# The first casting loads wait for another tile of x, and two small loads are issued later

## The edit

Pool's wait ahead of its first loads goes from tile 1 of the first quarter of x to tile 0. The load of `scalec` moves from the head of SyncE's queue, ahead of x, to just before the load of `w_proj`. The load of `vin` moves on ScalarE's queue from ahead of the three bias loads to behind them.

```diff
@@ sync_program
             def load_wp():
 
                 e.wait_ge(xn_ready, 8)
+                e.dma_start(out=scalec[:, :], in_=sc_d).then_inc(scale_in, 16)
                 e.dma_start(out=wpn, in_=wp_d).then_inc(wpx_in, 16)
...
-            e.dma_start(out=scalec[:, :], in_=sc_d).then_inc(scale_in, 16)
             for jt in range(4):
                 load_first(0, jt)
             load_wp()
@@ pool_program
-            e.wait_ge(x_in[0][1], 16)
+            e.wait_ge(x_in[0][0], 16)
             for jt in (0, 1, 2):
                 load_first(1, jt)
             load_ws(0)
@@ scalar_program
             e.dma_start(out=ident[:, :], in_=id_d).then_inc(id_in, 16)
-            e.dma_start(out=vin[:, :, :], in_=vi_d).then_inc(vin_in, 16)
             e.wait_ge(g_step, 3)
             for row in (0, 64, 96):
                 e.dma_start(out=brow[row:row + 1, 0, :], in_=bb_d).then_inc(bias_in, 16)
+            e.dma_start(out=vin[:, :, :], in_=vi_d).then_inc(vin_in, 16)
```

More of the change, by code:

```diff
@@ L201, in xslot, with xn2, turned2 @@
             return (xs[:, SLOT2[q]] if q < 2 else xthird if q == 2 else xlast)[:, jt, :]
-        def ring(n):
-            return n % 3
+        def xn2(n):
+            return xn[:, n % 3, :]
+        def turned2(n):
+            return tr[n % 3], 16 * (n // 3 + 1)
         def scaled(i):
@@ L247, in turn @@
                     out=xnT[:, q % 2, :, 128 * jt:128 * (jt + 1)],
-                    in_=xn[:, ring(n), :]).then_inc(tr[ring(n)], 16)
+                    in_=xn2(n)).then_inc(turned2(n)[0], 16)
             def store(q, jt):
@@ L457, in ffn @@
                              bias3[:, 512 * c:512 * (c + 1)], start=True, stop=False)
-                e.wait_ge(tr[ring(n)], 16 * (n // 3 + 1))
+                e.wait_ge(*turned2(n))
                 for c in range(2):
@@ L638, in moments @@
                 if n >= 3:
-                    e.wait_ge(tr[ring(n)], 16 * (n // 3))
-                e.activation(xn[:, ring(n), :], xslot(q, jt), AF.Square,
+                    e.wait_ge(*turned2(n - 3))
+                e.activation(xn2(n), xslot(q, jt), AF.Square,
                              bias=nm[:, n:n + 1],
@@ L648, in apply2 @@
                                   scale=r2[:, n:n + 1]))
-                e.activation(xn[:, ring(n), :], xslot(q, jt), AF.Identity,
+                e.activation(xn2(n), xslot(q, jt), AF.Identity,
                              bias=nb[:, n:n + 1],
```

## The program it belongs to

```python
# x: (8, 2048, 1024) float32, one batch element per core
def attn(x):
    residual = x
    xn = rms_norm(x)
    M = (xn @ W_m.T).reshape(B, T, 256, 2, 2)
    M = M / jnp.maximum(jnp.sqrt(jnp.sum(jnp.square(M), axis=(-2, -1), keepdims=True)), 1e-06)
    S = parallel_prefix_matmul(M)          # running product of 2x2 matrices over T
    h = jnp.matmul(S, v_vec[None, None]).squeeze(-1).reshape(B, T, 512)
    return residual + out_scale * (h @ W_proj.T)

def ffn(x):
    return jnp.tanh(x @ weight @ aux_weight1 @ aux_weight2 + bias)

x = x + attn(layernorm(x))
x = x + ffn(layernorm(x))
```

## Baseline

| what | before |
|---|---|
| time, median of 3 runs (lowest to highest) | 265.08 us (263.94 to 265.66) |
| time of the profiled execution | 264.31 us |
| its span on the slowest core, core 1 | 262.8 us |
| spans of the eight cores | 259.2 to 262.8 us |
| busy on core 1: TensorE matmul / VectorE / ScalarE / GpSimd | 218.6 / 200.2 / 173.7 / 34.6 us |
| share of the chain of work that ended last: TensorE / DMA / ScalarE | 70% / 14% / 8% |
| TensorE idle ahead of the scan matmuls (L398), released by the DMA of `ws` | 7.2 us in 3 waits |

### Profiler output for the unedited kernel

How to read it: one execution, slowest core, us unless ns; L and a number is a source line. 1 busy time by engine, 2 the same in 40 slices (tenths; PEclk the granted TensorE clock), 3 DMA queues, 4 the chain that set the end, 5 groups by cost and what they waited for, 6 DMA issues and landing times.

```text
span 262.8 us, 3633 instructions; the slowest of 8 cores (259.2 to 262.8 us)
## 1 busy us (share of the span) xinstructions
PE 218.6 (83%) x1056; PEld 100.7 (38%) x1056; DVE 200.2 (76%) x330; ACT 173.7 (66%) x249; POOL 34.6 (13%) x61
## 2 busy tenths in 40 slices
PE   0033768599999399999999999999999999996891
PEld 0022233234444144454444444444444444442340
DVE  0389606888987899979999998898999889661131
ACT  2064359925569999999954888778567663379231
POOL 2082000200010000000000221143431110013000
PEclk9999999869999979999999999999999999999799
DMA  3969999999975219808938076423966753632623
GB/s 52 263 132 225 143 168 170 170 260 249 311 132 85 52 40 311 132 1 313 121 58 314 0 268 132 82 42 83 360 185 198 163 154 100 240 102 54 165 82 160
DMA packets 30490, 41.19 MB, mean 157 GB/s; under 512 B 22403, under 2 KB 22403, under 8 KB 30086
## 3 DMA queue, kind: packets, MB, share of 16 engines
q1 hardware_dynamic: 26000, 24.13, 32.8%
q0 software_dynamic: 4176, 16.78, 30.6%
q10 hardware_dynamic: 294, 0.05, 0.1%
HBM read 35.70 MB, written 8.39 MB: 168 GB/s over the span
## 4 chain that ended last, share of the span: by engine, by line
PE 70%; DMA 14%; ACT 8%; issue 3%; POOL 1%; DVE 1%; SPq 0%; ACTq 0%; DVEq 0%; POOLq 0%
PE ps L461 20%; PE ps L398 20%; PE ps L426 11%; DMA ws<-w_scan 9%; PE ps L441 9%; PE ps L412 7%; DMA xs<-x 4%; PE ps L456 2%; ACT xn L580 1%; PE ps L384 1%; ACT xn L578 1%; DMA xnT<-xn 1%; ACT xn L640 1%; POOL xs L317 1%; ACT bt L658 1%
## 5 line engine op out<-in xcount | busy, mean ns | idle before, releaser
L398 PE MATMUL ps<-xnT,ws 128*128 128x512 bf16 x256 | 61.8, 399 | 10.3 <-DMA ws<-w_scan 7.2
L461 PE MATMUL ps<-w,xnT 128*128 128x512 bf16 x256 | 59.5, 387 | 3.7 <-DMA xnT<-xn 3.7
L398 PEld LDWEIGHTS ps<-xnT,ws 128*128 128x128 bf16 x256 | 25.6, 102 | 43.1 <-issue 17.1
L461 PEld LDWEIGHTS ps<-w,xnT 128*128 128x128 bf16 x256 | 25.3, 99 | 35.6 <-issue 7.0
L384 PE MATMUL ps<-ident_sb,xn 128*128 128x128 bf16 x128 | 11.0, 241 | 24.3 <-ACT xn L568 22.2
L412 PE MATMUL ps<-w,w 128*128 128x512 bf16 x128 | 30.3, 394 | 0.3 <-ACT w L626 0.3
L441 PE MATMUL ps<-wpb,hT 128*128 128x512 bf16 x128 | 29.9, 379 | 0.0
L426 PE MATMUL ps<-w,w 128*128 128x512 bf16 x128 | 28.8, 379 | 0.0
L600 ACT ACTIVATE ab<-ps 128x1024 f32<-128x1024 f32 x16 | 16.4, 1023 | 17.6 <-PE ps L398 17.6
L658 ACT ACTIVATE bt<-ps 128x1024 f32<-128x1024 f32 x16 | 16.2, 1014 | 17.2 <-PE ps L461 17.2
L336 POOL TENSOR_SCALAR ve<-ss 128x1 f32<-128x1 f32 x16 | 6.9, 432 | 110.2 <-ACT xn L640 110.2
(11 more groups left out here) (86 smaller groups left out, 318.2 us busy)
## 6 DMA issues: line engine op xcount, KB each, us to landing
w<-w_ffn POOLq DMA_DIRECT2D x8, 512.0 KB, 9.6
xs<-x POOLq DMA_DIRECT2D x2, 2048.0 KB, 31.6
xs<-x SPq DMA_DIRECT2D x2, 2048.0 KB, 10.0
y<-xs SPq DMA_DIRECT2D x8, 512.0 KB, 3.5
xs<-x SPq DMA_DIRECT2D x4, 512.0 KB, 10.5
xs<-x POOLq DMA_DIRECT2D x4, 512.0 KB, 9.6
ws<-w_scan POOLq DMA_DIRECT2D x4, 512.0 KB, 20.0
w<-w_ffn1t POOLq DMA_DIRECT2D x2, 1024.0 KB, 32.6
```

The costliest lines, as they stand in the source:

```text
L398: mm = e.matmul(pair("m", q, h, ep)[:, 512 * e2:512 * (e2 + 1)], ws[:, job, e2, g, :], xnT[:, q % 2, g, :], start=(g == 0), stop=(g == 7))
L461: mm = e.matmul(pair("f", q, jt)[:, 512 * c:512 * (c + 1)], xnT[:, q % 2, g, 128 * jt:128 * (jt + 1)], w123[:, g, 512 * c:512 * (c + 1)], ...
```

## Measured

The kernel now needs 0.85% less time.

| what | after | before, timed beside it |
|---|---|---|
| time, median of 4 runs (lowest to highest) | 262.41 us (261.76 to 262.87) | 265.07 us (263.94 to 265.66) |
| ratio with its 95% interval | 0.9915 (0.9889 to 0.9942) | |
| time of the profiled execution | 262.84 us | 264.31 us |
| its span on the slowest core | 261.3 us, core 3 | 262.8 us, core 1 |

So the change makes the kernel faster by 0.6% to 0.85%, about 1.6 to 2.3 us by the ratios and 2.0 to 2.7 us by the medians.

What follows compares the result with a forecast made beforehand. DMA bringing the scan weights was taken to set the start up to 40.3 us; 2.4 us of idle DMA time, under a 2.9 us bound, gave 265.08 - 2.2 = 262.9 us, likely between 260.8 and 265.2 us.

Steps and rivals of the forecast that it cites:

- Idle time as the measure: DMA engines after 13 us: the weight stream can only fill idle time, 1.5 us plus 0.9 us, 2.4 us together.
- Pool's release 2.5 us earlier: Pool's casting loads: released at tile 0 of x, readable at 9.56 us, not at 12.06 us; 2.2 us taken off the chain.
- The scale's issue ahead of x, at most 0.40 us: Head of x's queue: taking the scale's issue from ahead of x gives at most another 0.40 us, making the bound 2.9 us.
- x has 2.3 us of slack: Before the first scan matmul: weights, not x, set the start, so overlapping the last x tiles before 13 us costs little.
- The way to a slower kernel: Pool's packets delay tiles 1 to 3 of x by some 3.5 us: about 266.3 us; chance 0.06 of slower by over 1%.

## Looking back

### Why the prediction came out right in its time and wrong in its parts

The forecast was 262.9 us, and 262.41 us were measured, inside the range of 260.8 to 265.2 us. The direction was right, and so was the frame: a stream of DMA that brings the scan weights until about 40 us sets the start, it can gain only by moving into time in which the DMA engines idle, and what is gained reaches the end through a chain that is mostly TensorE. What frees that idle time was mostly wrong, so that the time came out so near is in part luck.

**Main cause of the measured outcome.** The DMA engines had two holes at the start, and the change fills both. Over the eight cores their busy share rose from 0.06 to 0.95 between 4 and 5 us and from 0.43 to 0.93 between 13 and 15 us, which is 0.9 and 1.0 us of DMA time, 1.9 us together; from 15 to 20 us it rose from 0.84 to 0.98, another 0.7 us. By 40 us each core had moved 7.25 MB instead of 6.82 MB, at the 171 GB/s of the stretch from 30 to 40 us some 2.5 us of transfer. The last slice of the scan weights released TensorE at 38.4 us instead of 40.3 us on the slowest cores, and the median time fell by 2.7 us in one timing and 2.0 us in another. Moving the scale's load alone took the share at 4 to 5 us to 0.83 and the time down by 1.0 us; with Pool's earlier wait alone the share at 13 to 15 us was 1.02 and the time fell by 0.6 us, which is not clear of noise. On the slowest core the 1.9 us shrank to 0.2 us by 47 us, because TensorE was granted half its clock around 40 us (32 scan matmuls took 8.75 us against 7.07 us), and grew to 1.4 us by 60 us, because a second drop was shorter than before (8.75 us against 9.93 us). The prediction had no term for the clock.

**Idle time as the measure: right, but only one hole was seen.** The prediction summed 2.4 us of idle time from 13 to 20 us on the slowest core. The mean of the eight cores was less, 1.14 us in 13 to 15 us (2 x 0.57) and 0.8 us in the next 5 us. The second hole, at 4 to 5 us, lay before the stretches that were read.

**Pool's release 2.5 us earlier, worth most of 2.2 us: too large.** This term failed. With the wait alone moved, Pool came 2.6 us earlier and the kernel took 263.99 us against 264.44 us, ratio 0.9977 (0.9947 to 1.0008), thus 0.6 us by the ratio. The prediction let these loads overlap tiles 1 to 3 of x at little cost. But they share the engines with x: by 13 us no more bytes had moved than before (2.03 against 2.02 MB), and by 40 us 0.15 MB more.

**The scale's issue ahead of x, at most 0.40 us: too small.** This step failed in the other direction. The prediction priced the load of the scale by its issue on SyncE. Its cost was elsewhere: with the 4 KB of scale at the head of the queue, the DMA engines stood nearly still between 4 and 5 us, although tiles of x had been issued from 1.5 us on. With the scale alone moved the kernel took 263.08 us against 263.96 us, ratio 0.9962 (0.9932 to 0.9993), which is 1.0 us. The initial state, which the prediction gave no term, brought 0.9965 (0.9945 to 0.9985) by itself. With both small loads moved and Pool still waiting for tile 1 of x, the ratio was 0.9945 (0.9906 to 0.9984), 1.3 us by the medians. So the sum came out near the measured time because one term was too large and two were too small: luck, not a right account of the parts.

The Trainium skill, DMA: Bandwidth & Descriptors, section Specifications, gives 512 B as the least transfer for full rate. The scale is 32 B and the initial state 16 B for each partition, so both lie far below that. The traces show the engines nearly still behind the scale (share 0.06); whether its small pieces are the reason no run here shows.

**x has 2.3 us of slack: right, and then used up.** Tile 0 landed earlier, but the path of x did not move: the first turn started at 16.86 us against 16.73 us, because VectorE waits for the bias row between tiles 0 and 1 (12.47 us against 12.33 us). After the change x is what releases the first scan matmul on five of eight cores, at 25.1 us on the slowest.

**The way to a slower kernel, Pool's loads taking turns with x: real, but further off.** With the wait taken out altogether Pool issued at 2.2 us, a tile of x landed as late as 21.3 us, the first scan matmul came at a median of 27.2 us against 25.1 us, and the kernel was as slow as before, 264.40 us, ratio 1.0003 (0.9974 to 1.0031). It had moved the same 7.25 MB by 40 us as the changed kernel. So bytes are not all that counts: x must come before the weights. The Trainium skill, DMA: Bandwidth & Descriptors, section Queues, rings and completion order, says that a DMA engine goes round-robin over its queues packet by packet; this run fits that, since the slowest tile of x took 14.6 to 18.8 us to land on the eight cores once Pool's loads were on the engines from the start, against 10.5 to 12.8 us in the changed kernel; the order of the packets itself is in no trace here.

**What stays open.** The intervals of the kernel with Pool's wait alone changed and of the one with the two small loads alone moved overlap, so the share of each is known only roughly: the small loads half to three quarters (1.3 us of 2.0 to 2.7 us, or 1.45 us by the ratio), the wait the rest. The mean span of the eight cores over the runs behind the ratios, a steadier figure than the slowest core, fell by 0.4 us with the wait alone, 0.8 us with the scale alone, 0.3 us with the initial state alone, 1.0 us with both loads moved and 1.2 us with the whole change (standard error of each near 0.2 us). It says the same: the scale brings most, the wait something, and the initial state less than its 0.9 us on the slowest core suggest. By what the load of the initial state acts was not found; the hole at 4 to 5 us stays when it alone is moved (0.19).

### What to carry to other kernels

When a stream of loads sets the start of a kernel, look at the DMA share from the first microsecond in short stretches, and over all cores: a hole there bounds the gain, and the shift of a release does not. A small load that is needed late does not belong at the head of the queue that brings the first large one, and its cost is not its issue time. Do not start the next stream at once: the loads that are needed first then lose (1.0003 of the time before, against 0.9915 to 0.9940 with a wait for the first tile). Whether it waits for the first tile or the second made a difference here that is hardly clear of noise.

### What the runs showed of the hardware that was not expected

- A load of 4 KB (128 partitions of 32 B) ahead of four loads of 512 KB on one queue went with a hole of almost 1 us: DMA share 0.06, 0.18 and 0.19 between 4 and 5 us in the three kernels that have it there, and 0.82 to 0.95 in the five kernels or traces that do not (means of eight cores; with Pool's wait alone changed two cores had 0.40 and 0.68 in that microsecond). Moving this load alone made the difference in one of the pairs (0.06 to 0.83).
- A busy share does not say how many bytes move: between 5 and 8 us of the changed kernel on its slowest core the share was 0.95 at 107 GB/s, and in the 2.5 us from 9.5 us 0.94 at 372 GB/s.
- The granted clock can take back what earlier data gave: on the slowest core after the change TensorE, idle for 2.26 us ahead of 32 scan matmuls, had a clock of 0.50 from 40 to 42 us and took 8.75 us for them, where the kernel before took 7.07 us for the same matmuls at 1.00. What brings the drop is open: on core 5 of the kernel before TensorE was idle for 2.21 us ahead of them and kept 1.00.
